# Expert products that hold the up weights, and scatters that follow each other without a wait

## What was changed

The columns of the up weights become the matrix in the array and the 256 rows of x stream, so up gives h with the hidden units on the partitions, as down wants it. ACT and DVE copy each tile's up weights, high and low half, from the table of all experts into a pair of buffers with fixed addresses. The transposes of h are gone; the halves of h are formed from SBUF; h has one buffer instead of two. In the step, `parts` of tile j comes first, then up of j + 1, x of j + 2, and down of tile j itself. A third row of `tile_table` says whether a tile's first row follows the first row of the tile before by 256; if it does, its scatter waits for the tile two before and not for the tile before.

```diff
-        def in_order(fori, up, x_turn, down, h_turn):
+
+        def in_order(fori, parts, up, x_turn, down):
 
             def step(k, j, end=None):
+                parts(k, j)
                 if end is None or j + 1 < end:
                     up(k, j + 1)
                 if end is None or j + 2 < end:
                     x_turn(k, j + 2)
-                h_turn(k, j)
-                if j > 0:
-                    down(k, j - 1)
+                down(k, j)
 
             x_turn(0, 0)
             up(0, 0)
             x_turn(0, 1)
             for j in range(RING):
                 step(0, j)
-            with fori(0, NT // RING - 2) as k:
+            with fori(0, LOOPS) as k:
                 for j in range(RING, 2 * RING):
                     step(k, j)
-            k = NT // RING - 2
-            for j in range(RING, 2 * RING):
-                step(k, j, 2 * RING)
-            down(k, 2 * RING - 1)
+            for j in range(RING, RING + LAST):
+                step(LOOPS, j, RING + LAST)
...
-            with pool.Fori(0, NT // RING) as k:
-                for j in range(RING):
-                    pool.wait_ge(sem("y_ready"), k * RING + (j + 1))
-                    pool.wait_ge(sem("ids_ready"), k * RING + (j + 1))
-                    pool.wait_ge(sem("added"), k * (RING * NB * 16) + j * (NB * 16))
-                    carrier(pool)
-                    for b in range(NB):
-                        pool.indirect_dma_start(out=acc, out_offset=bass.IndirectOffsetOnAxis(ap=ids[j][:, b:b + 1], axis=0),
-                                                in_=y[j][:, b], in_offset=None, compute_op=ALU.add).then_inc(sem("added"), 16)
-            pool.wait_ge(sem("added"), NT * NB * 16)
+
+
+
+            def add(k, j):
+
+                pool.wait_ge(sem("y_ready"), k * RING + (j + 1))
+                pool.wait_ge(sem("ids_ready"), k * RING + (j + 1))
+                carrier(pool)
+                for b in range(NB):
+                    pool.indirect_dma_start(out=acc, out_offset=bass.IndirectOffsetOnAxis(ap=ids[j % RING][:, b:b + 1], axis=0),
+                                            in_=y[j % RING][:, b], in_offset=None, compute_op=ALU.add).then_inc(sem(f"in_place{j % 2}"), 16)
+
+            def apart(k, j):
+
+                other = pool.value_load(tile_table[0:1, bass.ds(k * RING + (2 * NT + j), 1)], min_val=0, max_val=NB * 16)
+                pool.wait_ge(sem(f"in_place{j % 2}"), k * (RING * NB * 8) + (j // 2) * (NB * 16))
+                pool.wait_ge(sem(f"in_place{(j - 1) % 2}"), k * (RING * NB * 8) + ((j - 1) // 2) * (NB * 16) + other)
+
+            for j in range(RING):
+                if j > 0:
+                    pool.wait_ge(sem(f"in_place{(j - 1) % 2}"), ((j + 1) // 2) * (NB * 16))
+                add(0, j)
+            with pool.Fori(0, NT // RING - 1) as k:
+                for j in range(RING, 2 * RING):
+                    apart(k, j)
+                    add(k, j)
+            for j in range(RING, RING + NT % RING):
+                apart(NT // RING - 1, j)
+                add(NT // RING - 1, j)
+            for i in range(2):
+                pool.wait_ge(sem(f"in_place{i}"), (NT + 1 - i) // 2 * (NB * 16))
...
+            def own_part(k, j):
+
+                e = act.value_load(tile_table[0:1, bass.ds(k * RING + (j + NT), 1)], min_val=0, max_val=E - 1)
+                act.activation(own_hi[j % 2][:].rearrange("p k n -> p (k n)"), up_hi[:].rearrange("p e n -> p (e n)")[:, bass.ds(e * (NK * HID), NK * HID)],
+                               ACT.Copy).then_inc(sem("own_hi_ready"), 1)
...
-            def ht_part(k, j):
-
-                for b in range(NB):
-                    act.wait_ge(sem("ht_done"), k * (NB * RING) + (NB * j + b + 1))
-                    act.activation(ht_hi[j % 2][b][:].rearrange("p k t -> p (k t)"), bank_ht[b], ACT.Copy).then_inc(sem("ht_hi_ready"), 1)
-
-            def down_part(k, j):
+            def y_part(k, j):
 
                 act.wait_ge(sem("down_done"), k * RING + (j + 1))
                 if j >= RING:
-                    act.wait_ge(sem("added"), k * (RING * NB * 16) + (j - RING + 1) * (NB * 16))
+                    act.wait_ge(sem(f"in_place{j % 2}"), k * (RING * NB * 8) + ((j - RING) // 2 + 1) * (NB * 16))
                 act.activation(y[j % RING][:].rearrange("p b d -> p (b d)"), bank_y[:], ACT.Copy, scale=gates[:, 3:4]).then_inc(sem("y_ready"), 1)
 
-            in_order(act.Fori, up_part, xt_part, down_part, ht_part)
-
+            def parts(k, j):
+
+                for b in range(NB):
+                    act.wait_ge(sem("h_ready"), k * (NB * RING) + (NB * j + b + 1))
+                    act.activation(ht_hi[j % 2][b][:].rearrange("p k t -> p (k t)"), h[b][:], ACT.Copy).then_inc(sem("ht_hi_ready"), 1)
+                if j > 0:
+                    y_part(k, j - 1)
+                if k is not LOOPS or j + 2 < RING + LAST:
+                    own_part(k, j + 2)
+
+            act.wait_ge(sem("part_hi"), 2 * E)
+            act.wait_ge(sem("table_ready"), 1)
+            act.wait_ge(sem("id_next"), 2 * PAIRS)
+            own_part(0, 0)
+            own_part(0, 1)
+            in_order(act.Fori, parts, up_part, xt_part, lambda k, j: None)
+            y_part(LOOPS, RING + LAST - 1)
...
+                after(dve.scalar_tensor_tensor(out=past[:, 1:NT], in0=rows_f[:, 0:NT - 1], scalar=float(ROWS), in1=rows_f[:, 1:NT],
+                                               op0=ALU.add, op1=ALU.not_equal))
+                after(dve.tensor_scalar(tile_table[:, 2 * NT + 1:3 * NT], past[:, 1:NT], float(NB * 16), None, ALU.mult))
...
+            def own_part(k, j):
+
+                e = dve.value_load(tile_table[0:1, bass.ds(k * RING + (j + NT), 1)], min_val=0, max_val=E - 1)
+                dve.tensor_copy(own_lo[j % 2][:].rearrange("p k n -> p (k n)"), up_lo[:].rearrange("p e n -> p (e n)")[:, bass.ds(e * (NK * HID), NK * HID)])\
+                   .then_inc(sem("own_lo_ready"), 1)
...
             def up_part(k, j):
 
                 for b in range(NB):
+                    if j > 0:
+                        dve.wait_ge(sem("ht_lo_ready"), k * (NB * RING) + (NB * (j - 1) + b + 1))
                     dve.wait_ge(sem("relu_ready"), k * (NB * RING) + (NB * j + b + 1))
-                    dve.scalar_tensor_tensor(out=h[j % 2][b][:], in0=sc[:, NB * (j % 2) + b, :], scalar=0.0, in1=relu[b][:], op0=ALU.max, op1=ALU.mult)\
+                    dve.scalar_tensor_tensor(out=h[b][:], in0=sc[:, NB * (j % 2) + b, :], scalar=0.0, in1=relu[b][:], op0=ALU.max, op1=ALU.mult)\
                        .then_inc(sem("h_ready"), 1)
 
-            def ht_part(k, j):
-
-                if j >= RING:
-                    dve.wait_ge(sem("added"), k * (RING * NB * 16) + (j - RING + 1) * (NB * 16))
-                dve.tensor_copy(ids[j % RING][:], xe[j % RING][:, :, D]).then_inc(sem("ids_ready"), 1)
+            def parts(k, j):
+
                 for b in range(NB):
                     dve.wait_ge(sem("ht_hi_ready"), k * (NB * RING) + (NB * j + b + 1))
-                    dve.tensor_tensor(ht_lo[j % 2][b][:].rearrange("p k t -> p (k t)"), bank_ht[b],
+                    dve.tensor_tensor(ht_lo[j % 2][b][:].rearrange("p k t -> p (k t)"), h[b][:],
                                       ht_hi[j % 2][b][:].rearrange("p k t -> p (k t)"), ALU.subtract).then_inc(sem("ht_lo_ready"), 1)
-
-            in_order(dve.Fori, up_part, xt_part, lambda k, j: None, ht_part)
-
+                if j >= RING:
+                    dve.wait_ge(sem(f"in_place{j % 2}"), k * (RING * NB * 8) + ((j - RING) // 2 + 1) * (NB * 16))
+                dve.tensor_copy(ids[j % RING][:], xe[j % RING][:, :, D]).then_inc(sem("ids_ready"), 1)
+                if k is not LOOPS or j + 2 < RING + LAST:
+                    own_part(k, j + 2)
+
+            dve.wait_ge(sem("part_lo"), 2 * E)
+            dve.wait_ge(sem("table_ready"), 1)
+            dve.wait_ge(sem("id_next"), 2 * PAIRS)
+            own_part(0, 0)
+            own_part(0, 1)
+            in_order(dve.Fori, parts, up_part, xt_part, lambda k, j: None)
...
             def x_turn(k, j):
 
-                if j > 2:
-                    experts["down", id(k), j - 3] = expert_of(k, j - 3)
+                if j > 1:
+                    experts[0] = expert_of(k, j - 2)
                 pe.wait_ge(sem(f"xe_in{j % RING}"), k * 16 + (j // RING + 1) * 16)
                 for n in range(NK):
                     for b in range(NB):
                         last = pe.transpose(bank_x[:, n * ROWS + b * P:n * ROWS + (b + 1) * P], xe[j % RING][:, b, n * P:(n + 1) * P], ident[:])
                 last.then_inc(sem("xe_used"), 1)
 
+
             def up(k, j):
 
-                e = experts.pop(("up", id(k), j)) if ("up", id(k), j) in experts else expert_of(k, j)
+                pe.wait_ge(sem("own_hi_ready"), k * RING + (j + 1))
+                pe.wait_ge(sem("own_lo_ready"), k * RING + (j + 1))
```

(50 more changed lines are left out.)

## The program it belongs to

```python
def _moe(x, gate_w, w_up, w_down, expert_bias):      # 8 experts, 2 for each token, hidden 512
    xf = x.reshape(-1, dim)                          # 8192 x 256
    scores = jax.nn.sigmoid(xf @ gate_w.T)
    _, sel = jax.lax.top_k(scores + expert_bias, TOP_K)
    top_scores = jnp.take_along_axis(scores, sel, axis=-1)
    def body(acc, ew):
        e, wu, wd = ew
        w_t = jnp.sum(jnp.where(sel == e, top_scores, 0.0), axis=-1)
        h = jnp.square(jax.nn.relu((xf * w_t[:, None]) @ wu.T))
        return (acc + h @ wd.T, None)
...
x = x + jnp.tanh(g_ffn[1]) * _L1_ffn_ref(_layernorm(x, axis=-1), ...)
```

## Baseline

| | before |
|---|---|
| time, median of 3 | 1899.62 us (1893.13 to 1899.84) |
| profiled execution | 1894.43 us, span 1892.6 us |
| TensorE busy in the span | 1709.3 us (90%) |
| DVE, ACT, POOL busy | 1049.6, 688.7, 732.2 us |
| part 2 on TensorE | about 1388 to 1877 us |

### One profiled run, no edit

The page is one execution under the profiler, slowest core; times in us unless marked ns, Lnnn a source line. Parts: engine busy times, 40 slices in busy tenths (PEclk is TensorE's granted clock), DMA queues, the critical chain, the costliest instruction groups (busy, mean ns, idle before and its releaser), DMA issues.

```text
span 1892.6 us, 41245 instructions
## 1 busy us (share of the span) xinstructions
PE 1709.3 (90%) x13746; PEld 1479.2 (78%) x13747; DVE 1049.6 (55%) x2777; ACT 688.7 (36%) x1257; POOL 732.2 (39%) x1002
## 2 busy tenths in 40 slices
PE   5799998999989899898998989987099999999996
PEld 3687777877878777787787877776089999999996
DVE  2465656656666665656656556565644444444442
ACT  1333323323233332333323323333344444444442
POOL 3133434334343334434444333432224444444444
PEclk9999999989999999999999989999599999999998
DMA  4310101101011010110101101031634445444443
GB/s 116 71 34 22 38 26 46 32 23 38 26 46 31 23 38 20 48 30 27 38 26 46 31 24 38 20 95 32 189 52 76 77 75 78 78 73 75 74 78 45
DMA packets 174251, 96.97 MB, mean 51 GB/s; under 512 B 103056, under 2 KB 167952, under 8 KB 174224
## 3 DMA queue, kind: packets, MB, share of 16 engines
q1 hardware_dynamic: 147344, 60.88, 13.4%
q0 software_dynamic: 26880, 35.73, 11.7%
HBM read 44.77 MB, written 46.76 MB: 48 GB/s over the span
## 4 chain that ended last, share of the span: by engine, by line
PE 60%; issue 17%; POOL 13%; DVE 4%; ACT 3%; DMA 1%; SPq 1%; POOLq 0%; ACTq 0%; DVEq 0%
PE bank L1454 23%; PE scores L1454 11%; POOL sorted_rows L1068 4%; PE bank L1644 4%; PE scores L1644 3%; PE bank L1510 3%; POOL rstd L1007 2%; PE scores L1601 2%; POOL x L1016 2%; PE scores L1588 2%; PE bank L1694 2%; PE bank L1716 2%; PE scores L1716 2%; ACT routed L1161 1%; PE scores L1626 1%
## 5 line engine op out<-in xcount | busy, mean ns | idle before, releaser
L1085 POOL DMA_INDIRECT out<-y,ids x144 | 224.2, 1557 | 319.1 <-ACT y L1197 230.7
L1434 DVE SCALAR_TENSOR_TENSOR h<-scores,relu 128x512 f32<-128x512 f32 x144 | 99.6, 692 | 264.6 <-ACT relu L1184 252.6
L1123 ACT ACTIVATE turned_x<-bank 128x512 f32<-128x512 f32 x160 | 95.5, 597 | 373.1 <-PE bank L1510 373.1
L1304 DVE TENSOR_REDUCE mx<-scores 128x16 f32<-128x1232 f32 x128 | 183.6, 1434 | 70.7 <-PE scores L1569 48.6
L1454 PE MATMUL bank<-w,turned_x 128*128 128x256 f32 x768 | 201.1, 407 | 10.6 <-ACT turned_x L1123 9.7
L1007 POOL TENSOR_TENSOR rstd<-var,half_power 128x2 f32<-128x2 f32 x96 | 67.8, 706 | 314.6 <-DVE var L1260 314.2
L1454 PEld LDWEIGHTS bank<-w,turned_x 128*128 128x128 f32 x768 | 146.1, 200 | 34.3 <-ACT turned_x L1123 11.8
L1068 POOL DMA_INDIRECT sorted_rows<-routed,place x128 | 129.3, 1010 | 111.0 <-ACT routed L1161 43.9
L1454 PE MATMUL bank<-down_hi,ht_hi 128*128 x576 | 168.5, 292 | 1.1 <-ACT y L1197 1.0
L1454 PE MATMUL bank<-down_lo,ht_hi 128*128 x576 | 162.6, 282 | 0.0
L1454 PE MATMUL bank<-down_hi,ht_lo 128*128 x576 | 162.5, 282 | 0.0
(11 more groups left out here) (203 smaller groups left out, 4003.2 us busy)
## 6 DMA issues: line engine op xcount, KB each, us to landing
xe<-sorted_rows SPq DMA_DIRECT2D x72, 257.0 KB, 3.1
x_new<-x_rows SPq DMA_DIRECT2D x32, 256.0 KB, 2.8
out<-x_end SPq DMA_DIRECT2D x32, 256.0 KB, 2.2
raw<-w_up_t SPq DMA_DIRECT2D x8, 512.0 KB, 6.3
raw<-w_down_t SPq DMA_DIRECT2D x8, 512.0 KB, 6.5
ctx<-ctx_t SPq DMA_DIRECT2D x32, 77.0 KB
vb<-v_rows SPq DMA_DIRECT2D x64, 38.5 KB
sorted_rows<-zero_rows SPq DMA_DIRECT2D x9, 257.0 KB
```

The lines of the kernel that those rows point to most:

```text
L1085: pool.indirect_dma_start(out=acc, out_offset=bass.IndirectOffsetOnAxis(ap=ids[j][:, b:b + 1], axis=0), in_=y[j][:, b], in_offset=None, co ...
L1123: act.activation(turned_x[u][:].rearrange("p k t -> p (k t)"), bankA[:], ACT.Copy).then_inc(sem(f"t_ready{u}"), 1)
L1304: dve.tensor_reduce(mx[u][:, g, :, 0:2 * NC], sc[:, 0:NJ, 0:NC * PK].rearrange("p j (h s) -> p j h s", s=S), AX.X, ALU.max).then_inc(sem(f ...
L1434: dve.scalar_tensor_tensor(out=h[j % 2][b][:], in0=sc[:, NB * (j % 2) + b, :], scalar=0.0, in1=relu[b][:], op0=ALU.max, op1=ALU.mult)\
```

## Measured

Faster: a run takes 2.9% less time than it did.

| | before | after |
|---|---|---|
| time, median of 4 | 1897.52 us (1893.13 to 1899.84) | 1841.37 us (1838.83 to 1844.18) |
| profiled execution | 1894.43 us, span 1892.6 us | 1842.13 us, span 1840.3 us |
| TensorE busy | 1709.3 us (90%) | 1659.8 us (90%) |
| DVE, ACT, POOL busy | 1049.6, 688.7, 732.2 us | 1095.0, 760.7, 733.6 us |

After to before is 0.9709, 95% interval [0.9692, 0.9725]: the kernel is 2.9% faster.

What follows compares the result with a forecast made beforehand. The prediction took TensorE to bound the expert stage, at 6.92 us a tile before and 6.17 us after. From 1899.6 us it took 54 us for 72 tiles and added 2 us for the start: 1848 us, range 1838 to 1868.

Steps and rivals of the forecast that it cites:

- TensorE sets the pace of the stage, and a tile goes from 6.92 to 6.17 us: Expert stage, last 500 us: TensorE busy 100.00 of 100 us; each tile of 256 rows 0.75 us less.
- The copies of the weights lie off the path: Expert stage: two copies of 1,024 columns per tile, on ACT and DVE, done two tiles ahead, expected not to delay TensorE.
- the 4.6 us that were allowed for: Expert stage: work per tile that ACT and DVE would each stay under with the new copies.
- twice the 0.69 us of a 512-column operation: Expert stage: the most that DVE's new copy would cost per tile, on top of 3.17 us.
- The scatter "should neither cost nor bring time by itself": Expert stage: two issues of 1.56 us per tile; dropping the landing wait inside an expert would change the time by nothing.
- near 6.2 us: Expert stage: what a tile's scatter could come to with the wait for the landing of the tile before.
- The start loses 1 to 3 us: Start: two small table operations and the first copy would add 1 to 3 us.
- The sum, 1848 us: Whole kernel: 1899.6 - 54 + 2 = 1848 us, range 1838 to 1868.
- The saving of 54 us: Expert stage: 72 tiles, each 0.75 us shorter, would save 54 us.

## Review

### Why the prediction was right in its time and wrong in one step

The main cause of the 54 to 56 us is that TensorE, busy 100 us of 100 in the expert stage before and after, lost the eight transposes of h, 0.87 us of each of 72 tiles, for 0.13 us more on the up products. Of that gain 34 us would not have come if each tile's scatter still waited for the landing of the one before. With the up products changed alone the kernel took 1875.42 us, with the scatters changed alone 1897.07 us, with both 1841.37 us, with neither 1895.45 us (19 runs) and 1897.52 us (4 runs). So the up products alone give 20 us, the scatters alone none, and both together 54 us: they do not add up, because each alone leaves the other limit standing.

Point by point:

- **TensorE sets the pace of the stage, and a tile goes from 6.92 to 6.17 us.** Right. A tile took 6.19 us: 2.88 us for up in 24 matmuls, 2.87 us for down, 0.44 us for the transposes of x. That is 0.73 to 0.74 us less, and 72 tiles give 53 us. With eight transposes per tile put back, waiting for nothing, the tile took 7.06 us and the kernel 1900.66 us.
- **The copies of the weights lie off the path.** Right. ACT's copy took 1.06 us, DVE's 0.69 us, and the engines came to 4.37 and 3.85 us of a tile (70.66 and 62.23 us of 100), both under the 4.6 us that were allowed for; with both left out from the third tile on the kernel took 1841.72 us, the same. DVE's copy was bounded at twice the 0.69 us of a 512-column operation and took that time once. The Trainium skill, page "VectorE: DVE Perf Modes", section "Mode 2×_2P", says that a copy with one SBUF source reads it through both ports, two fp32 elements a cycle, and that an operation on two tensors can't. The trace agrees: the subtraction that forms the low half of 1,024 weight columns in part 1 took 1.20 to 1.23 us, the copy of 1,024 columns 0.69 us.
- **The scatter "should neither cost nor bring time by itself".** This step failed. It is true of the kernel before, where the scatter change alone measured a ratio of 1.0007 [0.9992, 1.0023]. It is false beside a TensorE that needs 6.19 us: with the up change made and the waits kept, the kernel was 34 us slower than with both. Two things were wrong in it. The chain from one scatter to the next was put "near 6.2 us", and no row was given for the landing; in the run that kept the waits one tile read 1.56 us issue, 0.30 us gap, 3.85 us from the second issue to its landing and 0.89 us to the next issue, 6.60 us, and 6.74 us on average. And a chain that comes near the new pace was treated as if it had no price, when the question is which of two nearly equal limits is the longer after the change. The rows to see it by stood in the kernel before: in its last tiles, where its scatters were held by their landings, they already followed each other by 6.36 to 6.51 us, over the 6.17 us that was forecast for TensorE. The sum came out right because the change has both parts and so takes this limit away, a limit that the prediction had not priced.
- **The start loses 1 to 3 us.** Too much: the profiles show some 0.6 us. The two new table operations took 0.22 and 0.19 us, and from the first operation on the table to the last it was 11.04 us and not 10.57. From the first transposes of x to the first up product it was 2.84 us and not 2.70. The profile after has these first transposes at 1372.15 us and not at 1368.82 us, but 2.8 us of that were there when DVE began on the table (1357.10 against 1354.28 us), ahead of anything changed. From the first transposes to the end it is 523.8 us before and 468.2 us after, 55.6 us less, of which the tiles explain 53; the other 2.6 us stay open.
- **The sum, 1848 us.** It was 6.6 us too high: 2 us were put in for the start, and the base was 1899.6 us from three runs, where 19 runs have their median at 1895.45 us. The saving of 54 us was met: 1895.45 - 1841.37 = 54.1 us.

These are three of those tiles in the kernel before, the first issue of each (start us, length us, what, idle before and releaser):

```profile
1858.52 1.56 POOL L1085 DMA_INDIRECT out<-y,ids  x1 [3.10 <-DMA out<-y,ids]
...
1864.89 1.56 POOL L1085 DMA_INDIRECT out<-y,ids  x1 [2.95 <-DMA out<-y,ids]
...
1871.40 1.56 POOL L1085 DMA_INDIRECT out<-y,ids  x1 [3.09 <-DMA out<-y,ids]
```

The landing is the largest term of the scatter chain: in the run that kept the waits it took 3.5 to 5.2 us, 3.9 us in the median, from the start of an issue of 128 rows. The Trainium skill, page "DMA: Bandwidth & Descriptors", section "Anatomy of one DMA — SWDGE (gpsimd) path", puts most of a DMA's fixed part of about 2 us down to the receipt of the last write, so that a kernel that waits for each landing would pay it each time; no run here splits the 3.9 us.

### What to carry to other kernels

A chain of issue, landing and next issue that stands idle beside the bottleneck is a limit in waiting: before an engine is made faster, add up that chain for one tile and compare it with the new pace, not with the old. Read its length where it already binds, as in the last tiles of the kernel before, and do not take it for an upper bound: 6.36 to 6.51 us there became 6.74 us on average where it bound the whole stage. And two changes that each measure nothing, or little, can be worth most of the gain together; test them one at a time and as a pair before dropping either.

### What the runs showed of the hardware beyond that

POOL took 1.56 us to issue an indirect DMA of 128 rows in most cases, but 1.8 to 2.1 us in 21 of 144 in the run that kept the waits. It had a price: the 20 steps from tile to tile with a long issue took 7.04 us on average, the other 51 took 6.62 us. Of the 21, 18 overlapped DVE's copy of the low weights (the other three its subtraction for the low half of h). But 39 issues that overlapped the copy stayed at 1.56 to 1.7 us; in 26 of these it was the copy that took longer, 0.73 to 0.77 us where it takes 0.68 to 0.70 us alone. In the changed kernel all four issues that overlapped that copy were long (1.79 to 2.01 us), and none of the other 140; the kernel before, which has no such copy, had none over 1.61 us. With the waits kept, about half of the long ones came 26 to 28 us apart, once in four tiles.

The Trainium skill, page "SBUF — State Buffer", section "SBUF: two separate sides", says that GpSimd can't write descriptors while DVE runs an fp32 copy from SBUF to SBUF. The overlap in both kernels points that way; the 39 short ones speak against a block of POOL in every case. No run took the copy away while the waits were kept, so it is not shown that the copy is the cause of the long issues.
